# Fewer, wider weight transfers, another order of SyncE's queue and other junk products in a transformer layer

**Profile.** The page is one execution under the profiler, slowest core; times in us unless marked ns, Lnnn a source line. Parts: engine busy times, 40 slices in busy tenths (PEclk is TensorE's granted clock), DMA queues, the critical chain, the costliest instruction groups (busy, mean ns, idle before and its releaser), DMA issues.

```text
span 246.3 us, 4945 instructions; the slowest of 8 cores (241.5 to 246.3 us)
## 1 busy us (share of the span) xinstructions
PE 221.0 (90%) x1952; PEld 158.8 (64%) x1952; DVE 136.5 (55%) x537; ACT 97.3 (40%) x222; POOL 27.7 (11%) x42
## 2 busy tenths in 40 slices
PE   3699689999989988979989989999899998988995
PEld 3467246674735656968665758776676667877874
DVE  2824995449288699988877755275060115313241
ACT  2025626951738951547232764611132452011220
POOL 4002340000110100200020100000000401300080
PEclk9869959999999999999999999998555999999999
DMA  6999990000000000000000180000000000001001
GB/s 139 286 310 206 278 255 24 3 0 0 3 0 1 3 0 0 4 0 0 3 7 1 39 305 3 3 3 3 4 0 0 3 3 1 0 0 45 0 0 43
DMA packets 8938, 12.16 MB, mean 49 GB/s; under 512 B 1602, under 2 KB 7282, under 8 KB 8916
## 3 DMA queue, kind: packets, MB, share of 16 engines
q1 hardware_dynamic: 8770, 11.82, 16.9%
q10 hardware_dynamic: 146, 0.04, 0.1%
HBM read 11.29 MB, written 0.52 MB: 48 GB/s over the span
## 4 chain that ended last, share of the span: by engine, by line
PE 67%; DVE 14%; ACT 10%; issue 3%; DMA 3%; SPq 0%; DVEq 0%; ACTq 0%
PE psg L410 27%; PE psq L410 26%; PE pso L410 10%; PE psg L413 5%; DMA ST<-in_wada 3%; ACT PQ L1510 2%; DVE nm L1025 2%; DVE M L1019 1%; DVE JD L1038 1%; ACT QK L1510 1%; DVE TU L1022 1%; DVE sf L1022 1%; ACT M L1510 1%; DVE sf L1019 1%; ACT zT L1510 1%
## 5 line engine op out<-in xcount | busy, mean ns | idle before, releaser
L1510 ACT ACTIVATE PQ<-psq 128x1024 f32<-128x1024 f32 x28 | 27.8, 1027 | 16.3 <-PE psq L410 16.3
L410 PE MATMUL psq<-QK 32*64 32x128 f32 (+4 forms) x416 | 30.7, 317 | 0.0
L410 PEld LDWEIGHTS psq<-QK 32*128 32x128 f32 (+1 forms) x416 | 23.9, 176 | 5.8 <-issue 5.1
L1932 POOL TENSOR_TENSOR R<-R,rhoT 128x256 f32<-128x256 f32 x16 | 11.2, 725 | 89.3 <-ACT R L1510 89.3
L1025 DVE TENSOR_REDUCE nm<-psq 128x8 f32<-128x1024 f32 (+1 forms) x12 | 12.4, 1042 | 7.1 <-PE psq L410 7.1
L410 PE MATMUL pso<-PQ,Vg 128*32 128x256 f32 (+2 forms) x256 | 13.3, 343 | 0.4 <-ACT OTL L1513 0.4
L1022 DVE SCALAR_TENSOR_TENSOR R<-psg,R 128x512 f32<-128x512 f32 x4 | 2.8, 690 | 19.6 <-POOL R L1932 13.3
L410 PE MATMUL psg<-wqkv,M 128*128 128x512 f32 (+1 forms) x32 | 13.2, 554 | 0.3 <-ACT M L1513 0.3
L410 PE MATMUL psq<-ST 32*128 32x256 f32 x128 | 13.1, 400 | 0.0
L410 PE MATMUL pso<-QK 128*128 128x512 f32 (+1 forms) x32 | 12.4, 539 | 0.0
L410 PE MATMUL psg<-wqkv 128*128 128x128 f32 x100 | 12.3, 279 | 0.0
(11 more groups left out here) (266 smaller groups left out, 425.0 us busy)
## 6 DMA issues: line engine op xcount, KB each, us to landing
QK<-in_w1T SPq DMA_DIRECT2D x2, 512.0 KB, 13.9
QK<-in_w SPq DMA_DIRECT2D x2, 512.0 KB, 14.3
WiT<-in_WiT SPq DMA_DIRECT2D x1, 1024.0 KB, 6.7
WoT<-in_WoT SPq DMA_DIRECT2D x1, 1024.0 KB, 10.6
ST<-in_wada SPq DMA_DIRECT2D x1, 768.0 KB, 7.9
wqkv<-in_wqkv SPq DMA_DIRECT2D x1, 768.0 KB, 9.6
R<-in_wada SPq DMA_DIRECT2D x1, 768.0 KB, 10.7
wat<-in_wat SPq DMA_DIRECT2D x1, 768.0 KB, 13.3
```

Of the source, the lines that this page charges most:

```text
L410: return e.matmul(o, lhsT, rhs, start=start, stop=stop, skip_group_check=True)
L1510: return e.activation(o, i, func, **kw)
L1932: e.tensor_tensor(R4, R4, rhoT[:, :], ALU.mult).then_inc(*pool_moe.mark(b, f"r{f}{j}"))
```

**Timings so far.**

| what | before |
|---|---|
| time, median of 3 | 251.09 us (250.59 to 256.93) |
| profiled execution | 248.34 us, span 246.3 us |
| TensorE busy | 221.0 us, 90% of the span |
| VectorE, ScalarE, GpSimd busy | 136.5, 97.3, 27.7 us |
| granted clock, 0 to 10 us and 10 to 17 us | 1.00 and 0.51 |
| granted clock, 165 to 185 us and 185 to 200 us | 0.64 and 0.80 |
| DMA | 8938 packets, 12.16 MB |

**Computes.**

```python
x = x + attn(cond(x, c[:, None, :], ...))      # ada = c @ w_ada + b_ada; norm, 16 heads, w_o, then w_f1, w_f2
def attn(h):
    Q, K, V = heads(h @ wq), heads(h @ wk), heads(h @ wv)
    local = window_attention(Q, K, V, 64)                      # masked softmax, blocks of 64
    rem = latent_attention(h @ wgq, pool(h @ wgk), pool(h @ wgv)) @ r_out_w
    return merge(sigmoid(Q @ gl) * local + sigmoid(Q @ gr) * rem) @ w_out
x = x + moe(demod(x, c, weight))               # top 2 of 4: sum of w_e * relu(z Wi + lora_e) @ Wo
```

**Change tried.** The host lays the weights out so that each partition's part is one run; w1T and w2 come together in two transfers, wo with a replicated bo, the gates, the LoRA matrix (six copies) and the small weights (`misc`) in one transfer each. The order string of SyncE and the numbers of junk products differ too; the strings of the other engines are as before.

```diff
     "SP": [
-        "****w*wmm*mmee",
+        "****wwmmmmee",
     ],
 KEEP = {
-    ('a', 0, 0): 4, ('lc', 0, 1, 1): 3, ('a', 1, 0): 2, ('pol', 0, 0): 6, ('pol', 0, 1): 1, ('mT', 0): 6,
-    ('qk', 0, 0): 4, ('qk', 1, 0): 1, ('h0', 0): 38, ('nmT', 0): 4, ('warm', 0): 11, ('warm', 1): 4, ('ob', 1): 5,
-    ('Q', 0): 3, ('po', 0, 1): 2,
+    ('a', 0, 0): 3, ('b', 0, 1): 5, ('a', 1, 0): 3, ('pol', 0, 0): 2, ('bias', 'v'): 4, ('mT', 0): 1, ('h0', 0): 39,
+    ('nmT', 0): 5, ('mT2', 1): 3, ('rv', 0): 4, ('warm', 0): 15, ('warm', 1): 1, ('qk', 0, 0): 3,
 }
...
             def setup():
                 load(e, "cond", condT[:, :, :], A["condT"].rearrange("p (c b) -> p c b", c=2))
                 load(e, "brow0", brow[0], A["brow0"])
+                load(e, "brow1", brow[1], A["brow1"])
...
                 for h in range(2):
-                    load(e, f"w1T{h}", wx[h][:, :, 0:256], chunks("w1T")[:, 4 * h:4 * h + 4])
-                    load(e, f"w2{h}", wx[h][:, :, 256:512], chunks("w2")[:, 4 * h:4 * h + 4])
-                load(e, "wo", wo[:, :, :], chunks("w_o"))
-                load(e, "bo", bo[:, :], A["b_o"].partition_broadcast(128))
-                load(e, "b1c", b1c, A["b1c"])
-                load(e, "brow1", brow[1], A["brow1"])
+                    load(e, f"w12{h}", WX[h], A[f"w12{h}"])
+                load(e, "wo", wob[:, :], A["wob"])
                 load(e, "wada1", wada[1], A["wada1"].rearrange("p (c n) -> p c n", c=2))
             def late(_):
-                chunks = lambda k: A[k].rearrange("(c p) n -> p c n", p=128)
                 yield
                 load(e, "mf", mf, A["masks"])
-                load(e, "wat0", wat[:, :, 0:768], chunks("wat")[:, :, 0:768])
-                load(e, "wat1", wat[:, :, 800:928], chunks("wat")[:, :, 768:896])
-                load(e, "sidx", sidx[:, :], A["sidx"].partition_broadcast(128))
-                yield
-                load(e, "gate0", gate[:, 0, :], A["gl"].partition_broadcast(128))
-                load(e, "gate1", gate[:, 1, :], A["gr"].partition_broadcast(128))
-                load(e, "w2c", w2c[:, :, :], chunks("weight"))
-                yield
-                for r in range(6):
-                    load(e, f"B{r}", Bf[16 * r:16 * r + 16, :], A["Bc"])
-                load(e, "wgkv", wgkv[:, :, :], chunks("wgkv"))
-                load(e, "ltm", ltm[:, :], A["ltm"].partition_broadcast(128))
-                yield
-                load(e, "b2", b2[:, :], A["b_f2"].partition_broadcast(128))
-                load(e, "wr", wr[:, :], A["r_out_w"])
-                load(e, "wout", wout[:, :, :], chunks("w_out"))
-                yield
-                load(e, "wrt", wrt[:, :, :], chunks("wrt"))
-                load(e, "bg", bg[:, :], A["bg"].partition_broadcast(128))
+                load(e, "wat", wat[:, :, 0:896], A["wat"].rearrange("p (c n) -> p c n", c=2))
+                yield
+                load(e, "gate", wj[:, 0:512], A["gate"])
+                load(e, "w2c", w2c[:, :, :], A["w2c"].rearrange("p (c n) -> p c n", c=2))
+                load(e, "Bc", Bf, A["Bc"])
+                yield
+                load(e, "misc", misc[:, :], A["misc"])
                 yield
                 w.wait_ge(*dve_lora.at(0, "Bst"))
                 w.wait_ge(*pool_mask.at(0, "mask"))
                 w.wait_ge(*dve_gates.at(0, "g11"))
                 w.wait_ge(*pe_demod.at(0, "w2sq"))
-                load(e, "WiT", WiT[:, :, :], A["WiT"].rearrange("(c p) n -> p c n", p=128))
-                load(e, "WoT", WoT[:, :, :], A["WoT"].rearrange("(c p) n -> p c n", p=128))
+                load(e, "WiT", wi, A["WiT"])
+                load(e, "WoT", wj, A["WoT"])
...
```

More of the change, by code:

```diff
@@ L164, in program @@
         psg = [ctx.enter_context(nc.psum_tensor(f"psg{i}", [128, 512], F32)) for i in range(3)]
-        idh = sb("idh", [128, 138])
+        idh = sb("idh", [128, 146])
         ident, hsel = idh[:, 0:128], idh[:, 128:138]
@@ L170, in program @@
         maskb = sb("maskb", [128, 1016], BF16)
-        sidx = sb("sidx", [128, 2])
-        ltm = sb("ltm", [128, 16])
         condT = sb("condT", [128, 2, 32])
@@ L175, in program @@
         bqkv = sb("bqkv", [128, 768])
-        wo = sb("wo", [128, 2, D])
-        bo = sb("bo", [128, D])
+        wob = sb("wob", [128, 3 * D])
+        wo, bo = wob[:, 0:512].rearrange("p (c n) -> p c n", c=2), wob[:, 512:768]
+        misc = sb("misc", [128, 1598])
+        two_of = lambda o, n: misc[:, o:o + 2 * n].rearrange("p (c n) -> p c n", c=2)
+        wgkv, wout, wrt = two_of(0, 256), two_of(512, 256), two_of(1024, 20)
+        b2, wr, ltm, sidx, bg = (misc[:, o:o + n] for o, n in ((1064, 256), (1320, 256), (1576, 16), (1592, 2), (1594, 4)))
         WG = sb("WG", [128, 2, 512])
@@ L180, in program @@
         bb1 = sb("bb1", [128, 1])
-        b2 = sb("b2", [128, D])
         wat = sb("wat", [128, 2, 928])
-        wgkv = sb("wgkv", [128, 2, 256])
-        wr = sb("wr", [128, D])
-        wout = sb("wout", [128, 2, D])
         w2c = sb("w2c", [128, 2, D])
@@ L190, in program @@
         WoT = sb("WoT", [128, 8, D])
-        wrt = sb("wrt", [128, 2, 20])
-        bg = sb("bg", [128, 4])
         Bst = sb("Bst", [96, FF], BF16)
@@ L272, in program @@
         brow = PQ[1].rearrange("p i n -> p (i n)")[0:1, 0:1536], OT2.rearrange("p g n -> p (g n)")[0:1, 0:768]
-        b1c = lf.rearrange("p t s d -> p (t s d)")[:, 0:8]
+        b1c = idh[:, 138:146]
         adaR = TU[0:96, 0, 0:256], TU[0:96, 0, 256:512]
@@ L289, in program @@
         two = (0, 1)
-        LOADS = ["cond", "idh", "wada0", "wada1", "brow0", "brow1", "b1c", "w1T0", "w1T1", "w20", "w21", "wqkv",
-                 "wo", "bo", "mf", "wat0", "wat1", "sidx", "gate0", "gate1", "w2c",
-                 *[f"B{r}" for r in range(6)], "wgkv", "ltm", "b2", "wr", "wout", "wrt", "bg", "WiT", "WoT"]
+        LOADS = ["cond", "idh", "wada0", "wada1", "brow0", "brow1", "w120", "w121", "wqkv", "wo", "mf", "wat", "gate",
+                 "w2c", "Bc", "misc", "WiT", "WoT"]
         loads = {n: (ctx.enter_context(nc.semaphore(f"d_{n}")), 16) for n in LOADS}
@@ L518, in gram @@
                             take(po, ("W", ic), act_gram.at(0, f"W{ic}"))
-                        w.wait_ge(*loads[f"w1T{f // 4}"])
-                        w.wait_ge(*loads[f"w2{f // 4}"])
+                        w.wait_ge(*loads[f"w12{f // 4}"])
                         v = wx[f // 4][:, f % 4, :]
@@ L527, in gram @@
                 bank = take(pg, ("b1p",), act_gram.at(0, "b1p"))
-                w.wait_ge(*loads["b1c"])
+                w.wait_ge(*loads["idh"])
                 for h in range(2):
@@ L679, in proj @@
                 turn4(bank, X[:, b % nb]).then_inc(*pe_proj.mark(b, "h0T"))
-                first(b, "wat0", "wat1")
+                first(b, "wat")
                 if not b:
@@ L695, in proj @@
                     for c in range(2):
-                        last = mm(bank[:, 0:288], h0T[:, c, 128 * t:128 * t + 128], wat[:, c, 512:800], c == 0, c == 1)
+                        last = mm(bank[:, 0:288], h0T[:, c, 128 * t:128 * t + 128], wat[:, c, 640:928], c == 0, c == 1)
                     last.then_inc(*pe_proj.mark(b, f"V{t}"))
@@ L700, in proj @@
                 for c in range(2):
-                    mm(bank[:, 0:256], wat[:, c, 800:928], h0T[:, c, :], c == 0, c == 1)
-                first(b, "wgkv")
+                    mm(bank[:, 0:256], wat[:, c, 512:640], h0T[:, c, :], c == 0, c == 1)
+                first(b, "misc")
                 w.wait_ge(*dve_proj.at(b, "hp"))
@@ L842, in mix @@
                 yield
-                first(b, "wr", "wout")
+                first(b, "misc")
                 bank = take(pg, ("rl", b), dve_mix.at(b, "rl"))
@@ L908, in moe @@
                 yield
-                first(b, "w2c", "wrt")
+                first(b, "w2c", "misc")
                 bank = take(pg, ("xs", b), act_moe.at(b, "xs1"))
@@ L1059, in gates @@
                     w.wait_ge(*pool_gates.at(0, f"gt{g}"))
-                    w.wait_ge(*loads["wat0"])
+                    w.wait_ge(*loads["wat"])
                     for c in range(2):
                         for k in range(2):
-                            o = 768 + 16 * g + 8 * k
+                            o = 896 + 16 * g + 8 * k
                             last = e.tensor_reduce(wat[:, c, o:o + 8].rearrange("p (e i) -> p i e", e=2),
@@ L1088, in lora @@
                 yield
-                for r in range(6):
-                    w.wait_ge(*loads[f"B{r}"])
+                w.wait_ge(*loads["Bc"])
                 w.wait_ge(*loads["idh"])
@@ L1265, in outp @@
                         w.wait_ge(*dve_fin.at(b - 1, "xb1"))
-                    w.wait_ge(*loads["bo"])
+                    w.wait_ge(*loads["wo"])
                     w.wait_ge(*pe_out.at(b, "wo"))
@@ L1359, in ff @@
                 yield from chain(s, b, ("z2",), ts(z, z, CL, 1.0, ALU.mult, ALU.min))
-                w.wait_ge(*loads["b2"])
```

(30 more changed lines are left out.)

**Predicted.** TensorE, busy for 90% of the span in a fixed order, was taken as the bound; 251 + 15 (wait) + 2 (low clock) - 3 (start) - 1 (removed junk) = 264 us, range 256 to 270.

**After the run.** The edit cost 11.3% of the run time.

The changed kernel takes 282.18 us (median of 5, 278.8 to 291.47) where the kernel before takes 253.69 us beside it: ratio 1.1132, 95% interval 1.0971 to 1.1294. It is slower by about 28 us, over twice the 13 us forecast.

What follows compares the result with a forecast made beforehand.

Steps and rivals of the forecast that it cites:

- SyncE stands at Bst with the rows behind it, and TensorE stands 13 to 17 us: Ahead of the first local scores: rows of maxima issued after Bst, weights and XR land near 149 us; 15 us in the sum.
- The low clock behind the wait costs 2 us: After TensorE's stand for the rows the clock should start low again, adding 2 us, by the start's half-clock stretch.
- The removed junk gives back 1 to 2 us: Junk products removed around the wait for the rows shorten TensorE's path by 1 to 2 us; 1 us in the sum.
- The start gains 3 us: Before the ada products, moved junk fills the wait for wada0, saving 1.5 us, and may keep the clock up; 3 us gained.
- The wider runs bring next to nothing: The other transfers are off TensorE's path, so longer runs as such bring next to nothing.
- The late low clock: Near 172 to 191 us; if it vanished with the moved junk, 8 us back, a way to end at 250 us.

**Why the prediction was right in its cause and wrong in its size.**

The main cause of the 28 us is the place of one star in SyncE's order string. It puts the loads of WiT and WoT, which must wait until VectorE has written Bst, ahead of the copies of the maxima that the first local scores need. With that star alone put back the changed kernel took 256.95 us beside 254.98 us for the kernel before; the old kernel with the new order alone took 278.65 us, 1.0964 times the time before (1.0754 to 1.1174).

- *SyncE stands at Bst with the rows behind it, and TensorE stands 13 to 17 us.* Right in its mechanism: 15.27 to 17.70 us on the eight cores, three of them a little above the range. SyncE waits for Bst until 141.24 us, and the last row lands 4.9 us after its issue began, behind 2.5 MB. The size is partly luck: WoT was reckoned with the 10.6 us of before and took 7.0, while the rows came 2.5 us behind it, which was not in the estimate. Moving Bst 23 us earlier on VectorE, with SyncE's order untouched, took the wait away and gave 257.47 us. In the kernel before the last copy of NML is issued from about 130.05 us (half of 1.04 us behind 129.53) and the scores start at 132.27 us without a wait, so it landed within 2.2 us. The Trainium skill says in "DMA: Bandwidth & Descriptors", section "Queues, rings and completion order", that each DMA engine takes the descriptors of a ring in their order, though a later one may finish its write first. The trace agrees with the order: the rows did not overtake the weights (4.9 us against at most 2.2).
- *The low clock behind the wait costs 2 us.* The mis-sized term: the stage of the first local scores took 24.2 us on the mean of the cores in place of 18.2, so 6.0 us, and 27 us on the slowest, at a granted clock of 0.52, close to 1.2 GHz where it had been 2.4. The clock alone cost more, about 7.9 us, as the stage takes 16.3 us at full clock with the new junk products. The 2 us came from a far shorter slow stretch elsewhere. With 78 junk products (products of no use) in the wait all eight cores began the stage at full clock, and four took 17.3 to 17.9 us. The Trainium skill, "TensorE: Matmul & The Clock Gate", section "HAM oscillation — how this bites in real kernels", has a kernel whose waits for DMA let each next piece start at the low clock. The trace agrees for the start of the stage. Four cores fell in the midst of it with no standing left; that goes with the moved junk (with the old junk seven of eight cores kept 1.00 there when no wait went ahead), but which of the products matters remains open.
- *The removed junk gives back 1 to 2 us.* Right for one stage, wrong in its sign for the whole. The stage of the first local scores holds 2 junk products in place of 10 and is 1.5 us shorter at full clock (16.3 in place of 17.8 us). But six products fewer in all hid that eight more stand in the stage from the first products with wat to the second sample's feed-forward: it took 26.5 us in place of 20.5. Two kernels that differ in the junk alone, both with the star put back, took 28.6 us (new junk) and 20.5 us (old junk) there, so it is the junk. About 1.7 us are the longer work, as one core at full clock with the new junk took 22.18 us; the rest is a low clock (with the star put back 0.67 to 0.81 with the new junk, 0.97 to 1.00 with the old). Junk was priced by its own duration, and not by the clock that goes with it. With the star put back, the other stages gave 4.5 us of these 8.1 back: the mean span of a core was 247.6 us against 244.0.
- *The start gains 3 us.* It was read from one core. In the kernel before, half the clock from 10 to 17 us stands on core 1 alone, the profiled one (0.51), and 1.00 on the seven others, of which core 4 is shown:

```profile
core 1: us, PE busy (x) PEld busy (x) DVE busy (x) ACT busy (x) POOL busy (x), PEclk, DMA share, GB/s
10.00:17.00 7.00, 6.88 (x39) 4.37 (x40) 3.48 (x22) 0.38 (x1) 0.00 (x0) 0.51 1.03 285
...
core 4: us, PE busy (x) PEld busy (x) DVE busy (x) ACT busy (x) POOL busy (x), PEclk, DMA share, GB/s
...
10.00:17.00 7.00, 6.59 (x54) 4.44 (x54) 4.49 (x29) 2.81 (x7) 1.39 (x2) 1.00 0.97 282
```

  On the mean the first products with wat start at 106.8 us in place of 106.5: no gain. Even the slowest core, which has the ada rows 3.4 us earlier (13.74 against 17.12), begins VectorE's first step behind the products with wqkv (it writes U) only 0.1 us earlier (23.87 against 23.97); its clock is 0.52 from 17 to 24 us, where it was 1.00.
- *The wider runs bring next to nothing.* Borne out: the layouts alone gave a mean span of a core of 244.0 us against 243.9, though packets fell from 8938 to 3658.

The sum was 251 + 15 + 2 - 3 - 1 = 264 us. By the stages it is + 15.6 (wait) + 6.0 (stage behind it: low clock less the removed junk) + 6.0 (stage ahead: more junk and a lower clock) + 0.3 (start) - 0.4 (rest) = + 27.5 us on the mean core. The late low clock, whose end was to give 8 us back if the forecast failed, did not end: the rest took 94.1 us in place of 94.5, from 87.8 us (clock 1.00) on one core to 99.5 us (0.86) on two.

**What to carry to other kernels.**

An issuing engine whose program waits is a queue too: before a transfer that must wait for a late event is moved forward, list every transfer behind it and when its reader needs it; moving the event forward, or the transfer back, frees them. Price a standing of TensorE with the clock of the whole stage behind it, and price junk by what the clock does without it. Look at the granted clock of all cores before a stretch of the profiled one is made a term of the sum.

**What the runs showed of the hardware.**

With the wait filled in part, a rest of 2.66 to 4.72 us, after some 13 us of dense products (12.67 us on core 3), was followed by the low clock on all eight cores: on four at the first group of local scores (0.56 to 0.63 us in place of 0.41), on four at the second or third. The stage took 20.1 to 25.9 us, where it takes 16.3 us at full clock. For the four that fell later it isn't shown that the rest is the cause: with the wait filled whole, the clock fell on four of eight cores within that stage though no standing went ahead of it, so that the same work took 17.3 to 24.4 us on cores that run the same program.

More products of no use in a stage don't by themselves keep its clock up: in two kernels that differ in their junk alone, the stage from the first products with wat to the feed-forward ran at 0.67 to 0.81 with 16 of them in it, and at 0.97 to 1.00 with 8.
